# Attention with small heads: scores and row maxima moved from one full TensorE array to two 64-row tiles of it, and the loops written out

## What was changed

The 16 heads of a unit are divided into two halves of 8. One half's stack lies in rows 0 to 63, the other's in rows 64 to 127: 48 rows of products and three rows for the maximum, 51 in all. A step takes two heads of each half for the scores, and one maxima tile of each half. The order on TensorE within a step is maxima of half 0, two scores of half 1, maxima of half 1, two scores of half 0, jobs, values. A maximum still waits for the reduction of its own bank one step earlier. The stack has three slots of a whole unit where it had four of half a unit, and is no longer zeroed at the start. All loops, the experts' too, are written out with constant waits; the extra semaphore increments of the loop form (`apart`) go from the attention. The order of the heads in the values and the projection's weights is permuted to fit.

```diff
-MROW = 96
+HALF = P // 2
+MROWS = TROWS + 3
...
+SLOTS_U = 3
...
+A_MAX = -16
...
-def run_blocks(eng, layer, emit):
-
-    for j in range(-1, layer.loops):
-        emit(Block(layer, j=j))
-    if layer.pairs - 1 - layer.loops > 1:
-        with eng.Fori(0, layer.pairs - 1 - layer.loops) as it:
-            emit(Block(layer, it=it))
...
+def run_blocks(layer, emit):
+
+    for j in range(-1, layer.pairs + layer.tail):
+        emit(Block(j))
...
-                        if some(g, 2):
-                            pe.wait_ge(z["exp_done"], at(lambda j: g(j) - 1))
-                        for i in range(4):
-                            ins = nc.tensor.matmul(score[s % 2][:, i, :],
-                                                   stack[:, slot, 4 * pp + i, kt * P:(kt + 1) * P],
-                                                   stack[:, slot, 4 * pp + i, NK:KQ], start=True, stop=True)
-                        ins.then_inc(z["qk_done"], 1)
...
-                        for t in range(QT):
-                            if some(gm, 1):
-                                pe.wait_ge(z["mx_taken"], at(lambda j: 2 * gm(j) + t - 1))
-                            nc.tensor.matmul(maxs[t], stack[0:MROW, slot, s % 8, NK + t * P:NK + (t + 1) * P],
-                                             stack[0:MROW, slot, s % 8, 0:NK], start=True, stop=True
-                                             ).then_inc(z["mx_ready"], 1)
...
+            def score_pair(g, f):
...
+                if g >= 2:
+                    pe.wait_ge(z["exp_done"], g - 1)
+                for i in range(2):
+                    rows = stack[HALF * f:HALF * f + MROWS, slot, s // KT * 2 + i]
+                    nc.tensor.matmul(score[g % 2][:, 2 * f + i, :], rows[:, kt * P:(kt + 1) * P], rows[:, NK:KQ],
+                                     start=True, stop=True).then_inc(z["qk_done"], 1)
...
+            def maximum(m, f):
...
+                if m:
+                    pe.wait_ge(z["mx_taken"], 2 * m + f - 1)
+                rows = stack[HALF * f:HALF * f + TROWS, slot, s // QT]
+                nc.tensor.matmul(maxs[f], rows[:, NK + t * P:NK + (t + 1) * P], rows[:, 0:NK],
+                                 start=True, stop=True).then_inc(z["mx_ready"], 1)
...
+            for g in layer.span:
...
+                m = layer.step(g, A_MAX)
+                for f in range(2):
+                    if m is not None:
+                        maximum(m, f)
+                    if layer.step(g, 0) is not None:
+                        score_pair(g, 1 - f)
+                for name, u in layer.jobs(g):
+                    job(name, u)
+                p = layer.step(g, A_PV)
+                if p is not None:
+                    outputs(p)
```

More of the change, by code:

```diff
@@ L73, in __init__ @@
         self.units = 2 * B if self.diff else B
-        self.pairs = self.units // 2
         self.steps = self.units * UNIT
+        self.span = range(A_LOAD, self.steps + R_SCATTER - UNIT + 1)
         self.order = {}
-        for g in range(-PAIR, self.steps + 2 * PAIR):
+        for g in self.span:
             for job in self.jobs(g):
[L79 to L84, removed]
@@ L86, in ends @@
-    def ends(self, u):
-        return not self.diff or u % 2 == 1
-    def jobs(self, g):
[L91 to L109, removed]
+                self.order[job] = len(self.order)
@@ new lines, in unit, with lead, end, chunk @@
+    def unit(self, g, p):
+        u, w = divmod(g - p, UNIT)
+        return u if w == 0 and 0 <= u < self.units else None
+    def lead(self, g, p):
+        u = self.unit(g, p)
+        return u if u is not None and (not self.diff or u % 2 == 0) else None
+    def end(self, g, p):
+        u = self.unit(g, p)
+        return u if u is not None and (not self.diff or u % 2 == 1) else None
+    def chunk(self, g, p):
+        c, w = divmod(g - p, UNIT // 2)
+        return c if w == 0 and 0 <= c < 2 * self.units else None
@@ new lines, in step @@
+    def step(self, g, p):
+        return g - p if 0 <= g - p < self.steps else None
+    def jobs(self, g):
+        found = [("ct", self.lead(g, A_CT)), ("k", self.unit(g, A_K)), ("xt", self.lead(g, A_XT)),
+                 ("q", self.unit(g, A_Q)), ("v", self.lead(g, A_V)), ("mt", self.chunk(g, A_MT)),
+                 ("ot", self.unit(g, P_OT)), ("on", self.end(g, P_ON)), ("proj", self.end(g, P_PROJ)),
+                 ("rt", self.end(g, R_XT)), ("rs", self.end(g, R_SCORE)), ("rc", self.end(g, R_COUNT))]
+        return [(name, u) for name, u in found if u is not None]
@@ L138, in live @@
     def live(self, f, n):
-        return self.it is not None or 0 <= f(self.j) < n
+        return 0 <= f(self.j) < n
     def some(self, f, least):
[L143 to L154, removed]
@@ L157, in run_blocks @@
-def run_blocks(eng, layer, emit):
-    for j in range(-1, layer.loops):
-        emit(Block(layer, j=j))
-    if layer.pairs - 1 - layer.loops > 1:
-        with eng.Fori(0, layer.pairs - 1 - layer.loops) as it:
-            emit(Block(layer, it=it))
[L164 to L167, removed]
+        return f(self.j) >= least
+def run_blocks(layer, emit):
+    for j in range(-1, layer.pairs + layer.tail):
+        emit(Block(j))
@@ L366, in att_sems @@
             d = {k: sem(f"{k}{n}") for k in names}
-            d["stack_in"] = [sem(f"stack_in{n}_{i}") for i in range(4)]
+            d["stack_in"] = [[sem(f"stack_in{n}_{i}_{f}") for f in range(2)] for i in range(SLOTS_U)]
             d["scattered"] = [sem(f"scattered{n}_{i}") for i in range(2)]
@@ L481, in start_vector @@
         def start_vector(dve):
-            for c in range(2):
-                nc.vector.memset(zero_view(c), 0.0).then_inc(zero_done, 1)
+            ones_rows(nc.vector, 0, ones_done)
             transposed(dve, range(FIRST))
@@ new lines, in att_sync, with load_context, spread @@
+            cs = a["ctx_1024"].rearrange("b (t p) c -> b p t c", p=P)
+            def load_context(u):
+                b = layer.batch(u)
+                if b:
+                    sp.wait_ge(z["job_ready"], layer.order[("ct", u - (2 if layer.diff else 1))] + 1)
+                sp.dma_start(ctx_sb[:], cs[b]).then_inc(z["ctx_in"], 16)
+            def spread(u, keys):
+                slot = u % SLOTS_U
+                sp.wait_ge(z["split_step"], 6 * u + (3 if keys else 6))
+                if keys and n == 0 and u == 0:
+                    sp.wait_ge(ones_done, 2 * SLOTS_U)
+                if keys and u >= SLOTS_U:
+                    sp.wait_ge(z["qk_done"], 4 * UNIT * (u - SLOTS_U + 1))
+                for t, (qp, kp) in enumerate(TERMS):
+                    for f in range(2):
+                        src = parts[HALF * f:HALF * f + HALF, u % 2]
+                        dst = stack[HALF * f + HD * t:HALF * f + HD * t + HD, slot]
+                        landed = z["stack_in"][slot][f]
+                        if keys and qp != kp:
+                            sp.dma_start(dst[:, :, 0:NK], src[:, kp, 0:NK]).then_inc(landed, 16)
+                        if not keys and qp == kp:
+                            sp.dma_start(dst[:, :, :], src[:, kp, :]).then_inc(landed, 16)
+                        if not keys and qp != kp:
+                            sp.dma_start(dst[:, :, NK:KQ], src[:, qp, NK:KQ]).then_inc(landed, 16)
@@ new lines, in send_maxima @@
+            def send_maxima(c):
+                slot, h = c // 2 % SLOTS_U, 4 * (c % 2)
+                sp.wait_ge(z["job_taken"], layer.order[("mt", c)] + 1)
+                for f in range(2):
+                    sp.dma_start(stack[HALF * f + TROWS:HALF * f + MROWS, slot, h:h + 4, NK:KQ],
+                                 max_rows[12 * f:12 * f + 12, c % 2, :]).then_inc(z["mrow_in"][c % 2], 16)
+            for g in layer.span:
+                u = layer.lead(g, A_LOAD)
+                if u is not None and u > 0:
+                    load_context(u)
+                c = layer.chunk(g, A_MT)
+                if c is not None:
+                    send_maxima(c)
+                u = layer.unit(g, A_KEYS)
+                if u is not None:
+                    spread(u, True)
+                u = layer.unit(g, A_QUERIES)
+                if u is not None:
+                    spread(u, False)
+                if n == 0 and g == layer.steps + UNIT:
@@ new lines, in outputs @@
+            def outputs(p):
+                u, s = divmod(p, UNIT)
+                col, pp, kt = s // 8, s // 4 % 2, s % KT
+                if s == 0 and u:
+                    pe.wait_ge(z["o_taken"], u)
+                if s % 8 == 0 and (not layer.diff or u % 2 == 0):
+                    pe.wait_ge(z["vpad_ready"], 4 * layer.batch(u) + 2 * col + 2)
+                pe.wait_ge(z["exp_done"], p + 1)
+                for i in range(4):
+                    ins = nc.tensor.matmul(oacc[32 * i:32 * i + 32, col, :], vpad[:, col, pp, kt, i, :],
+                                           probs[:, p % 4, i, :], start=(s == 0), stop=(s % 8 == 7),
```

(260 more changed lines are left out.)

720 lines of the change are left out of this document (200 added, 520 removed).

## The program it belongs to

```python
# layer 0: two score maps per head, their softmaxes subtracted
q1 = _split_heads(query @ q1_w.T, B, Nq)
q2 = _split_heads(query @ q2_w.T, B, Nq)
...
attn1 = jax.nn.softmax(jnp.einsum('bhqd,bhkd->bhqk', q1, k1) * SCALE, axis=-1)
attn2 = jax.nn.softmax(jnp.einsum('bhqd,bhkd->bhqk', q2, k2) * SCALE, axis=-1)
lambda_full = lambda_1 - lambda_2 + LAMBDA_INIT
diff_attn = attn1 - lambda_full * attn2
x = jnp.einsum('bhqk,bhkd->bhqd', diff_attn, v1)
...
# layer 1: one softmax
scores = jnp.einsum('bhqd,bhkd->bhqk', Q, K) / scale
attn = jax.nn.softmax(scores, axis=-1)
out = jnp.einsum('bhqk,bhkd->bhqd', attn, V)
...
# after each attention: layer norm, gate, two experts of eight for each token
h = jax.nn.silu(x @ w1[e].T) * (x @ w3[e].T)
out = out + w_tok[:, None] * (h @ w2[e].T)
```

## The kernel as it stood

| what | before |
|---|---|
| median of three executions (1194.13, 1193.19, 1193.84) | 1193.84 us |
| span of the profiled execution | 1191.8 us |
| TensorE matmul busy | 1024.8 us, 86% |
| VectorE busy | 786.2 us, 66% |
| ScalarE busy | 616.9 us, 52% |
| chain that ended last: TensorE | 70% |
| of it the lines of values, scores, maxima (L755, L724, L738) | 15%, 15%, 13% |
| reductions of maxima, L943 | 768, 501.2 us |

### One profiled run, no edit

How to read it: one execution, slowest core, us unless ns; L and a number is a source line. 1 busy time by engine, 2 the same in 40 slices (tenths; PEclk the granted TensorE clock), 3 DMA queues, 4 the chain that set the end, 5 groups by cost and what they waited for, 6 DMA issues and landing times.

```text
span 1191.8 us, 26260 instructions
## 1 busy us (share of the span) xinstructions
PE 1024.8 (86%) x7545; PEld 537.8 (45%) x7546; DVE 786.2 (66%) x2056; ACT 616.9 (52%) x897; POOL 433.8 (36%) x769
## 2 busy tenths in 40 slices
PE   3799999999999999974999945999999995399993
PEld 1244444444444444452666622444444543166662
DVE  4878878888888888535443437778888865444434
ACT  1177776767676766761333321577666673133331
POOL 5253544343434342331222222334355434122221
PEclk9799999999999999996999975899999997699997
DMA  3365452323333333110111133334444400111114
GB/s 88 60 170 130 97 134 49 89 48 86 49 85 49 85 49 77 52 46 23 41 36 38 36 91 58 57 55 82 88 103 95 95 12 21 28 37 38 38 39 117
DMA packets 82664, 79.53 MB, mean 67 GB/s; under 512 B 10553, under 2 KB 74561, under 8 KB 82593
## 3 DMA queue, kind: packets, MB, share of 16 engines
q1 hardware_dynamic: 71184, 45.48, 19.9%
q0 software_dynamic: 11408, 33.15, 9.6%
HBM read 28.09 MB, written 21.60 MB: 42 GB/s over the span
## 4 chain that ended last, share of the span: by engine, by line
PE 70%; DVE 10%; issue 6%; ACT 3%; DMA 3%; POOL 3%; SPq 2%; POOLq 1%; DVEq 0%; ACTq 0%
PE ps L755 15%; PE ps L724 15%; PE ps L738 13%; PE ps L1391 12%; DVE row_max L943 4%; PE ps L1413 4%; PE ps L1402 3%; PE ps L648 2%; ACT s_act L1356 2%; DMA stack<-max_rows 1%; DVE xn L1008 1%; POOLq L1569 1%; PE ps L657 1%; PE ps L654 1%; SPq L1298 1%
## 5 line engine op out<-in xcount | busy, mean ns | idle before, releaser
L943 DVE TENSOR_REDUCE row_max<-ps 128x1 f32<-128x512 f32 x768 | 501.2, 684 | 125.1 <-PE ps L738 120.6
L780 ACT ACTIVATE probs<-ps 128x1024 f32<-128x1024 f32 x384 | 393.1, 1024 | 184.3 <-PE ps L724 182.7
L738 PE MATMUL ps<-stack 96*128 96x512 bf16 x768 | 258.9, 403 | 43.4 <-DVE row_max L943 26.4
L755 PE MATMUL ps<-probs,vpad 128*32 128x256 f32 x3072 | 249.1, 393 | 0.4 <-ACT outT L773 0.3
L724 PE MATMUL ps<-stack 128*128 128x256 bf16 x1536 | 238.1, 278 | 3.4 <-DMA stack<-max_rows 3.4
L724 PEld LDWEIGHTS ps<-stack 128*128 128x128 bf16 x1536 | 120.5, 98 | 173.1 <-issue 119.8
L1391 PE MATMUL ps<-w_exp,s_rowsT 128*128 x312 | 156.5, 625 | 15.2 <-ACT s_rowsT L1344 10.5
L1327 POOL DMA_INDIRECT results<-s_out,s_place x78 | 74.7, 957 | 231.1 <-DVE s_dest L1549 135.7
L738 PEld LDWEIGHTS ps<-stack 96*128 96x128 bf16 x768 | 75.8, 99 | 130.4 <-DVE row_max L943 102.2
L1350 ACT COPY s_hidT<-ps 128x512 f32<-128x512 f32 x78 | 45.6, 585 | 171.0 <-PE ps L1402 171.0
L1537 DVE COPY s_out<-ps 128x128 f32<-128x128 f32 x78 | 22.7, 291 | 137.7 <-PE ps L1413 137.7
(11 more groups left out here) (200 smaller groups left out, 1009.4 us busy)
## 6 DMA issues: line engine op xcount, KB each, us to landing
stack<-parts SPq DMA_DIRECT2D x192, 64.0 KB
rows_in<-zero_rows POOLq DMA_DIRECT2D x21, 520.0 KB, 5.4
w_exp<-in_L_ffn_w_dram POOLq DMA_DIRECT2D x40, 256.0 KB, 4.6
stack<-parts SPq DMA_DIRECT2D x96, 96.0 KB
stack<-parts SPq DMA_DIRECT2D x192, 32.0 KB
s_rows<-rows_in SPq DMA_DIRECT2D x78, 65.0 KB, 1.8
ctx_sb<-in_ctx_dram SPq DMA_DIRECT2D x16, 256.0 KB, 3.1
w_exp<-results SPq DMA_DIRECT2D x32, 128.0 KB, 2.8
```

Source lines behind the costliest of these rows:

```text
L738: nc.tensor.matmul(maxs[t], stack[0:MROW, slot, s % 8, NK + t * P:NK + (t + 1) * P], stack[0:MROW, slot, s % 8, 0:NK], start=True, stop=Tr ...
L755: ins = nc.tensor.matmul(oacc[32 * i:32 * i + 32, f, :], vpad[:, f, pp, kt, i, :], probs[:, sp_ % 4, i, :], start=(sp_ % UNIT == 0), stop= ...
L780: nc.scalar.activation(probs[:, s % 4], score[s % 2], ACT.Exp, scale=SCALE).then_inc(z["exp_done"], 1)
L943: nc.vector.tensor_reduce(row_max[:, c2, t, s % 8:s % 8 + 1], maxs[t], axis=AX.X, op=ALU.max, negate=True).then_inc(z["mx_taken"], 1)
```

## On the chip

The kernel now needs 4.5% more time.

The changed kernel took 1248.85 us (median of 4, 1242.81 to 1252.49) against 1193.99 us of the kernel before (median of 4, 1193.19 to 1194.97): a ratio of 1.0449 (95% interval 1.0414 to 1.0484), so it is 4.5% slower. Its profiled execution has a span of 1243.6 us, 51.8 us more than before.

The account below looks back on a forecast made before the run. TensorE's order was taken to bound the attention step, and VectorE after the change. A gain of 0.17 us on 384 steps, 65 us, gave 1194 - 65 = 1129, say 1127 us, with a range of 1080 to 1170 us.

Parts of the forecast that it names:

- What bounds a step: Attention steps: TensorE's order sets the pace; overlapping scores and maxima take 0.45 us and not 0.9 us.
- The new pace: Attention steps with jobs: 1.66 us after 1.83 us, a gain of 0.17 us on 384 steps, 65 us.
- 1.52 us of work for VectorE: Attention step with jobs: VectorE's busy time of 1.52 us bounds the step once TensorE's falls to 1.4 us.
- 0.14 us of idle time: Attention step: VectorE idles about 0.14 us, for jobs and for the latency from matmul to reduction.
- The step that failed: The sum for the whole kernel: 1194 - 65 = 1129, say 1127 us, from the attention gain alone.
- should change little: Writing out the loops and dropping the zeroing: a few microseconds at most either way.
- The way to a slower kernel: Attention: row tiles run one after the other, 0.1 us more per step, ending at 1232 us; chance of slower 0.13.

## Review

### Why the prediction was wrong

**The main cause.** The kernel became 55 us slower because the new program queues the load of the next context rows on SyncE behind 12 small copies, so that TensorE, whose next job needs these rows, stood still for 87.8 us in 13 waits for it. With the load queued 8 steps earlier and nothing else changed, the new kernel took 1150.2 us, where it had taken 1248.9 us; the waits were gone. With the load put behind the copies in the old kernel, which has no row tiles, it took 1297.2 us in place of 1193.3 us (one execution). That the row tiles or their new order made the kernel slower is thereby excluded: with that one load early they come with a kernel 43 us faster than the one before.

**What bounds a step: right.** The prediction said that TensorE's order sets the pace, that a maximum and two scores of the other half would overlap, and that this saves 0.43 us of a step. Scores and maxima took 0.54 us in place of 0.97 us. It also said that a maximum would then wait for VectorE's reduction: with the load early, the weight loads of the maxima wait 235.7 us for reductions, where before they waited 102.2 us. The page "TensorEngine Tiling (Array Packing)" of the Trainium skill, section "Key Properties", says that different tiles can load weights and multiply in parallel; this trace agrees, with a maximum and scores of the other half starting 0.01 us apart.

**The new pace: right in kind, too large in size.** The forecast was a step of 1.66 us after 1.83 us, a gain of 65 us on 384 steps. With the context load early, first to last exponential of the two layers shows what it was. These are the exponentials of before, and then of the kernel with the early load (count, duration ns, first and last start):

```profile
L780 ACT ACTIVATE probs<-ps x256: 1022/1023/1030, 57.3 to 512.3; 128x1024 f32<-128x1024 f32 x128
L780 ACT ACTIVATE probs<-ps x128: 1022/1023/1027, 753.9 to 990.8; 128x1024 f32<-128x1024 f32 x128
```

```profile
L796 ACT ACTIVATE probs<-ps x256: 1004/1024/1035, 66.0 to 498.3; 128x1024 f32<-128x1024 f32 x128
L796 ACT ACTIVATE probs<-ps x128: 1004/1024/1030, 744.9 to 955.6; 128x1024 f32<-128x1024 f32 x128
```

Before it was 455.0 + 236.9 = 691.9 us for 382 intervals, or 1.81 us a step; with the early load it is 432.3 + 210.7 = 643.0 us, or 1.68 us. The 1.83 us of before came from one window and was 0.02 us above this mean, and the pace after was 0.02 us above the forecast, so that the gain was 49 us and not 65.

That the pace after came so near was in part luck. The 1.66 us were 1.52 us of work for VectorE and 0.14 us of idle time. The windows of the two stretches of exponentials with the early load (same columns as the windows above) give 526.9 us of work for VectorE in the 643.0 us:

```profile
66.00:498.30 432.30, 381.32 (x3892) 147.58 (x3895) 348.44 (x767) 313.00 (x390) 187.66 (x367) 0.98 0.41 86
744.90:955.60 210.70, 192.42 (x1974) 78.92 (x1974) 178.45 (x426) 157.27 (x201) 99.55 (x194) 0.98 0.37 77
```

That is 1.37 us of work and 0.30 us of idle time in a step: the one term was too large, the other too small.

Whether the row tiles or the written-out loops give this pace is in part settled by the trace of before. In layer 1 the old program has only one middle pair of units and writes it out too, so that it has no hardware loop there, and its exponentials still fall from 236.9 to 210.7 us. Other edits, such as the dropped extra semaphore increments, act there too. In layer 0, where five pairs did run in a loop, no run separates the two.

**The step that failed.** The sum held one term, the gain per step, and took for granted that all other work would arrive in time as it had. It said that writing out the loops and dropping the zeroing "should change little", a few microseconds at most. In its place the runs show 98.7 us: that is what the late load of the rewritten program cost, from 1150.2 to 1248.9 us. The rewriting had also moved every load and copy to new offsets, and what each of them stands behind on its queue was not looked at. The diff had it all: 12 copies at offset -27, the load at -40, 16 steps to a unit, and the old trace had the time for which SyncE is held by each copy, 2.65 us for four. By stage (us from first to last start of the exponentials, and what lies between), before, changed, and changed with the load early:

| stage | before | changed | early load |
|---|---|---|---|
| start to first exponential | 57.3 us | 68.7 us | 66.0 us |
| exponentials of layer 0 | 455.0 us | 475.7 us | 432.3 us |
| from there to the first of layer 1 (experts, lead-in) | 241.6 us | 255.8 us | 246.6 us |
| exponentials of layer 1 | 236.9 us | 251.2 us | 210.7 us |
| from there to the end (experts) | 201.0 us | 192.2 us | 192.6 us |

By the last two columns the late load cost 43 us in layer 0, 41 us in layer 1, and 12 us in the two lead-ins. The rest of the table holds smaller terms that the sum lacked, and that make the gain with the early load 43 us where the pace alone gives 49. The lead-ins are longer than before: the first by 9 us, and the second by 11 us, as it now takes 70.2 us from the start of the last copy of the experts' outputs to the first exponential, where it took 59.2 us. In the list of TensorE's waits, that of the maxima for stack copies stands at 27.0 us in place of 16.5 us. The experts are about 6 us shorter in each layer: from the start of their first matmul to that of their last output copy it is 135.8 and 135.2 us in place of 142.1 and 141.3 us. The written-out loops are the only edit in the experts' own code, so these 6 us are put down to them by comparison of the traces, not by a run of their own.

**The way to a slower kernel: wrong mechanism.** The prediction gave 13% to a slower result, through row tiles running one after the other, at 1232 us. The time did end on that side, at 1248.9 us, but the tiles overlapped and TensorE's new waits were for a load.

**The range.** 1080 to 1170 us would have held the kernel with the early load (1150 us), whose gain is two thirds of the forecast one. The range had no room for a stall that wasn't on the list.

### What to carry to other kernels

When a change re-times a software pipeline, check the supply of every stage and not only the stage it is for: on each queue, count what stands ahead of a load, multiply by the issue time of one from the trace, and compare it with the steps until its use. A load that a faster loop needs should be queued ahead of bursts of small copies, and as early as its buffer is free. If busy time falls on the engine that was the bottleneck while the pace stays the same, look at the longest single waits first; they name the missing supply.

### What the runs showed of the hardware

A small copy within on-chip memory holds SyncE's queue for 0.65 us (8 in 5.17 us), and the time to issue was what decided here. The page "DMA: Bandwidth & Descriptors" of the Trainium skill, section "Issuing engines are not separate DMA queues", calls the issue time usually small relative to the DMA itself. For the context load with the early offset the trace agrees, with 0.42 us of issue and a median of 2.9 us to landing. For the copies no view tells the landing, and here their number decided: 20 copies per unit make 13 us of issue in a unit of some 27 us.

The context load also landed later when it was queued right behind the copies: 4.8 us median in the changed kernel, 3.1 us before, 2.9 us with the early load.

Inside the attentions a stall cost more than its own length. Between the first and the last exponential of each layer, TensorE's waits for the context load in the changed kernel are 30.7 and 31.6 us, in 5 waits each, while these stretches are 43.4 and 40.5 us longer than with the early load. Windows of the changed kernel around one of the waits for the context load, at 299 to 305 us (length; busy us and count of PE, PEld, DVE, ACT and POOL; granted clock, DMA share, GB/s):

```profile
290.00:299.00 9.00, 7.92 (x90) 2.93 (x81) 7.85 (x15) 6.08 (x8) 3.85 (x12) 1.00 0.35 50
299.00:305.00 6.00, 0.00 (x0) 0.00 (x0) 0.72 (x2) 0.53 (x1) 0.74 (x1) 0.67 0.76 172
305.00:312.00 7.00, 6.58 (x47) 2.70 (x47) 2.59 (x5) 2.67 (x4) 0.00 (x0) 0.55 0.01 2
312.00:316.00 4.00, 3.68 (x34) 1.55 (x31) 3.23 (x9) 3.69 (x6) 1.87 (x3) 1.00 0.01 3
```

TensorE did nothing from 299 to 305 us, the granted clock fell in that time, and it stood at 0.55 of full speed, near its lower level of 1.2 GHz, in the 7 us after the wait, until it was back at 1.00. The values of one step took 1.08 us there and 0.64 us at full clock. The same follows the waits in the old kernel with the late load (1.08 us for the values behind a wait).

TensorE's starts on different row tiles don't always follow the program. With each maximum followed by the scores of its own half, the second maximum starts in some steps within 0.01 us of the first, and ahead of the scores that stand between the two in the program (320.43 us against 320.66 us in the timeline of that run).
